# Four graph layers on one core: runs of records copied in 2 pieces of 1052 bytes instead of 13 of 160, and 18 copies a turn of the sort instead of 20

## The chip, the cores and the metric

One core of one Trainium2 chip runs the whole program in one launch. The metric is device time in microseconds (us), the median of several executions. The profile is of one further execution of the same program. In what follows SyncE (SP) issues most transfers, TensorE (PE) multiplies, VectorE is DVE, ScalarE is ACT and GpSimd is POOL.

## What is computed

Four graph layers run one after the other over the same graph of 12,500 nodes and 212,500 edges, each followed by a residual sum and a layer norm over 128 features:

```python
edge_index = jnp.stack([src, dst])          # src, dst: (212500,) int32, sorted by dst
x = _layernorm(x + _L0_gnn_ref(x, edge_index, ...))               # attention, messages summed by src
x = _layernorm(x + _L1_gnn_ref(x, edge_index, edge_attr_8, ...))  # 8 heads, softmax over edges of one src
x = _layernorm(x + _L2_gnn_ref(x, edge_index, ...))               # GATv2, softmax over edges of one dst
x = _layernorm(x + _L3_gnn_ref(x, edge_index, edge_weight, edge_attr_50, ...))  # filter, summed by dst
return x                                     # (12500, 128) f32
```

Every layer needs, for each edge, rows of one of its nodes, and then sums the results over all edges that share the other node. The first two layers sum by src, the last two by dst. The edges come sorted by dst.

## The kernel before, in words

The program is a row of stages (the calls in `build`, L2401 on). Each stage ends with a barrier for all engines (L209, L210), so the time that one stage loses or wins is lost or won by the whole.

The first stages prepare the edges. Nodes are grouped in 98 windows of 128. The edges of a window are cut into tiles of 128 slots, the last one of each window padded, which gives up to 1792 tiles (`TPC`). For the order by dst this needs no sort: a tile is a run of neighbouring records in the natural order.

- `natural_rows` (L446) writes one record of 4 words (src, dst, weight, nothing) for each edge to the DRAM table `rec_rows`. A leading end row comes before them and 130 (`RUN`) trailing end rows after them. It also fills `rec_by_src` with empty records.
- `padded_tiles` (L525) works out for each tile the number of its first record, `tile_row`.
- `sort_by_src` (L779) is the stage around the change. Its main work is to put the edges in order by src. It has 104 turns (`G`), each of 16 chunks (`CHUNKS`) of 128 edges. In a turn TensorE and VectorE find the rank of each edge among those of its src (four steps of four chunks), ScalarE copies the 8 edge weights of each edge into a record (L869), and GpSimd scatters the 16 chunks of records to `rec_by_src` with 16 indirect DMAs (L841). Records, weights and positions have two buffers, used in turn.
- On the side, SyncE gathers the runs for the order by dst. In each turn it first issues the load of the turn's weights (L824), and then copies runs of 130 records (128 and one neighbour on each side, 520 words, 2080 bytes) from `rec_rows` to `tile_rec`, from DRAM to DRAM (L441, in `copy_tiles`). The start of each run is a number in SBUF that SyncE loads into registers four at a time (L437, `STEP` = 4). There are 5 groups of 4, so 20 copies a turn and 2080 in all, for 1792 tiles. Nobody waits for the copies before the stage's end (`copied`, L832).
- `padded_slots` (L606) reads `tile_rec` with one DMA (L633) and makes the tables for the order by dst. `src_run_slots` (L703) does so for the order by src.

The order of the work in the sort is written out by hand, engine by engine. SyncE, ScalarE and GpSimd each run their own list in order. SyncE's list in a turn is: wait until the weights of the turn before last have been copied (the `until` in the turn, which frees the buffer), the weight load, and then 5 times the load of four starts and four copies. The next turn's weight load stands behind all 20 copies. ScalarE copies the weights into the records at the end of its turn, and its next turn's copies for TensorE (L855, L863) stand behind that. GpSimd starts the scatters of a turn when both ScalarE (`weights_ready`) and VectorE (`places_ready`) are through with it.

The first two turns, and the last two, are written out; those between are a loop over pairs of turns (`pairs_ahead`), in which the addresses of the copies' targets are computed in registers too.

A contiguous copy of n words is cut by the language into equal pieces, as many as the largest divisor of n up to 16: 520 words into 13 pieces of 160 bytes.

After the preparation come the passes over the edges (s0 to s4) and the node stages (n0 to n5), which the change doesn't touch.

Of the kernel before, what the change touches and what calls it, by code (L numbers as in the profile page):

```python
# [25 lines left out]
I32 = mybir.dt.int32  # L26
# [4 lines left out]
P = 128  # L31
# [4 lines left out]
STEP = 4  # L36
# [94 lines left out]
class Machine:  # L131


    def __init__(self, nc, args, N, G, NB):
        self.nc, self.args, self.N, self.G, self.NB = nc, args, N, G, NB
        self.T = CHUNKS * G
        self.F = G * P
        self.NT = -(-(-(-(N + 1) // P)) // NB) * NB
        self.NP = self.NT * P
        self.NI = self.NT // NB  # L140
        self.E = E = EDGES if 0 <= CHUNKS * G * P - EDGES < CHUNKS * P else CHUNKS * G * P
        self.GP = padded_groups(E, self.NT)
        self.TP = self.GP * CHUNKS
        self.TPC = -(-self.TP // P) * P
        assert self.TP >= self.T

        def dram(name, shape, dt=F32):
            return nc.dram_tensor(name, shape, dt).ap()
        T, NP = self.T, self.NP
        self.rec_by_src = dram("rec_by_src", (2 * P * self.TP + P, SREC), I32)  # L150

        self.x_now = dram("x_now", (NP, D))
        self.t_ssrc = dram("t_ssrc", (NP, H))
        self.t_own = dram("t_own", (NP, H))
        self.t_gat = dram("t_gat", (NP, D + 3 * H))

        self.t_kv = dram("t_kv", (NP, 2 * D))
        self.t_xl = dram("t_xl", (NP, D))
        self.t_h3 = dram("t_h3", (NP, D))
        TPC = self.TPC  # L160
        self.tile_win = [dram(f"tile_win{w}", (TPC, 1), I32) for w in range(2)]
        self.tile_row = dram("tile_row", (TPC, 1), I32)
        self.rec_rows = dram("rec_rows", (1 + T * P + RUN, 4), I32)
        self.attr_rows = dram("attr_rows", (args["edge_attr_50"].shape[0], T * P + P))
        self.attr_moved = nc.alloc_semaphore("attr_moved")
        self.copies = -(-TPC // (STEP * G))
        self.tile_rec = dram("tile_rec", (self.copies * G * STEP, RUN * 4), I32)
        self.place_rows = [dram(f"place_rows{w}", (TPC, P), BF16) for w in range(2)]
        self.flag_rows = [dram(f"flag_rows{w}", (TPC, 4 * P), BF16) for w in range(2)]
        self.open_tiles = [dram(f"open_tiles{w}", (2, TPC)) for w in range(2)]  # L170
        self.src_slots = dram("src_slots", (P, TPC), I32)
        self.cut_slots = dram("cut_slots", (P, TPC))

        sb = nc.alloc_sbuf_tensor
        self.ps = nc.alloc_psum_tensor("ps", [P, 8, 512], F32)
        self.ident = sb("ident", [P, P], F32)
        self.ident16 = sb("ident16", [P, P], BF16)
        self.lane = sb("lane", [P, 1], F32)
        self.column = sb("column", [P, P], F32)
        self.win_cnt = sb("win_cnt", [P, 2, 2], F32)  # L180


SREC = H + 2
RUN = P + 2
EDGES = 212500
LEAD = -(1 << 20)
TAIL = 1 << 20
# [244 lines left out]
                          ).then_inc(ahead_ready, 1)  # L432


def copy_tiles(m, sp, row, step, copied):

    _, starts = m.nc.values_load_multi_w_load_instructions(  # L437
        row[0:1, bass.ds(step * STEP, STEP)], engines=(sp.engine,), min_val=0, max_val=m.E,
        skip_runtime_bounds_check_because="padded_tiles clamps the starts")
    for t in range(STEP):  # L440
        sp.dma_start(m.tile_rec[bass.ds(step * STEP + t, 1), :],  # L441
                     m.rec_rows[bass.ds(starts[t], RUN), :].rearrange("r c -> (r c)").unsqueeze(0)
                     ).then_inc(copied, 16)


def natural_rows(m):  # L446

    nc, T, G, ps = m.nc, m.T, m.G, m.ps
    NS = -(-T // P)
    GS = P // CHUNKS  # L450
    with stage(m, "natural") as s:
# [1 line left out]
        weight = s.sb("weight", [P, T])  # L453
        fields = s.sb("fields", [P, 2, T])
        rows = s.sb("rows", [P, 2, P, 4], I32)
        ends = s.sb("ends", [1, RUN + 1, 4], I32)
        pad = s.sb("pad", [m.attr_rows.shape[0], P])
        none = s.sb("none", [P, m.TP // 8, SREC], I32)
        none_ready, none_out = s.sem("none_ready"), s.sem("none_out")
# [4 lines left out]
        with nc.Block() as block:  # L464
            @block.sync
            def _(sp):
                sp.dma_start(rec[:].rearrange("p t c -> p (t c)"), m.args["rec_by_dst"]).then_inc(rec_in, 16)
                sp.dma_start(weight[:], m.args["edge_weight"]).then_inc(rec_in, 16)
                sp.wait_ge(none_ready, 1)
                for n in range(8):  # L470
                    sp.dma_start(m.rec_by_src[0:P * m.TP, :].rearrange("(p t) c -> p (t c)", p=P)[
                        :, n * (m.TP // 8 * SREC):(n + 1) * (m.TP // 8 * SREC)],
                        none[:].rearrange("p t c -> p (t c)")).then_inc(none_out, 16)
                sp.wait_ge(ends_ready, 1)
                sp.dma_start(m.attr_rows[:, T * P:T * P + P], pad[:]).then_inc(ends_out, 16)
                sp.dma_start(m.rec_rows[0:1, :], ends[:, 0, :]).then_inc(ends_out, 16)
                for i in range(NS):
                    n = min(P, T - i * P) // CHUNKS
                    sp.wait_ge(kept, i + 1)
                    for g in range(n):  # L480
                        at = m.rec_rows[1:1 + T * P, :].rearrange("(j g p) c -> j g (p c)", g=G, p=P)[:, i * GS + g]
                        sp.dma_start(at, rows[g * CHUNKS:(g + 1) * CHUNKS, i % 2].rearrange("p s c -> p (s c)")
                                     ).then_inc(stored[i % 2], 16)
                for b in range(2):
                    sp.wait_ge(stored[b], 16 * sum(min(P, T - i * P) // CHUNKS for i in range(b, NS, 2)))
                sp.dma_start(m.rec_rows[1 + m.E:1 + m.E + RUN, :].rearrange("r c -> (r c)").unsqueeze(0),
                             ends[:, 1:RUN + 1, :].rearrange("o r c -> o (r c)")).then_inc(ends_out, 16)
                sp.wait_ge(ends_out, 48)
                sp.wait_ge(none_out, 16 * 8)

# [12 lines left out]
            @block.vector  # L503
            def _(dve):
                ch = Chain(dve, chain)
                ch.link(dve.memset(none[:], 0))
                dve.memset(none[:, :, 1:2], m.N).then_inc(none_ready, 1)
                ch.link(dve.memset(rows[:], 0))
                ch.link(dve.memset(pad[:], 0.0))
                ch.link(dve.memset(ends[:], 0))  # L510
                ch.link(dve.memset(ends[:, 0:1, 1:2], LEAD))
                dve.memset(ends[:, 1:RUN + 1, 1:2], TAIL).then_inc(ends_ready, 1)
                dve.wait_ge(rec_in, 32)
                dve.tensor_copy(fields[:].rearrange("p c t -> p t c"), rec[:]).then_inc(fields_ready, 1)
                for i in range(NS):
                    n = min(P, T - i * P)
                    dve.wait_ge(turned, i + 1)
                    if i >= 2:
                        dve.wait_ge(stored[i % 2], 16 * sum(min(P, T - k * P) // CHUNKS for k in range(i % 2, i, 2)))
                    dve.tensor_copy(rows[0:n, i % 2, :, 2].bitcast(F32), ps[0:n, i % 2, 2 * P:3 * P])  # L520
                    dve.tensor_copy(rows[0:n, i % 2, :, 0:2].rearrange("p s c -> p c s"),
                                    ps[0:n, i % 2, 0:2 * P].rearrange("p (c s) -> p c s", c=2)).then_inc(kept, 1)
# [83 lines left out]
def padded_slots(m):  # L606
# [3 lines left out]
    with stage(m, "slots") as s:  # L610
# [17 lines left out]
        with nc.Block() as block:  # L628
            @block.sync
            def _(sp):  # L630
                sp.dma_start(win_i[:].unsqueeze(2), m.tile_win[BY_DST].rearrange("(i p) c -> p i c", p=P),
                             allow_slow_non_contiguous=True).then_inc(moved, 16)
                sp.dma_start(rec[:], m.tile_rec[0:TPC, :].rearrange("(i p) c -> p i c", p=P)).then_inc(moved, 16)  # L633
                sp.wait_ge(rows_ready, 1)
                sp.dma_start(m.place_rows[BY_DST].rearrange("(i p) c -> p i c", p=P), place16[:]).then_inc(stored, 16)
                sp.dma_start(m.flag_rows[BY_DST].rearrange("(i p) c -> p i c", p=P),
# [142 lines left out]
def sort_by_src(m, next_rank):  # L779
# [5 lines left out]
    with stage(m, "sort") as s:  # L785
# [13 lines left out]
        tile_no, spare_row, pos = (s.sb(n, [P, CHUNKS]) for n in ("tile_no", "spare_row", "pos"))  # L799
        pos_i = s.sb("pos_i", [P, 2, CHUNKS], I32)  # L800
        rec_out = s.sb("rec_out", [P, 2, CHUNKS, SREC], I32)
        row = s.sb("row", [1, m.copies * G * STEP], I32)
        row_clear, row_in, copied = s.sem("row_clear"), s.sem("row_in"), s.sem("copied")
        rec_in, chain, spare, sent = s.sem("rec_in"), s.sem("chain"), s.sem("spare"), s.sems("sent", 2)
        weight_in = s.sems("weight_in", 2)
# [10 lines left out]
        with nc.Block() as block:  # L816
            @block.sync
            def _(sp):
                sp.dma_start(rec[:].rearrange("p t c -> p (t c)"), m.args["rec_by_dst"]).then_inc(rec_in, 16)

                def turn(g, par, first, last):

                    until(sp, weights_ready, g - 1)
                    sp.dma_start(weight[:, par], m.args["edge_attr_8"][:, bass.ds(g * (CHUNKS * H), CHUNKS * H)]  # L824
                                 ).then_inc(weight_in[par], 16)
                    for n in range(m.copies):
                        copy_tiles(m, sp, row, g * m.copies + n, copied)
                sp.wait_ge(row_clear, 1)
                sp.dma_start(row[:, 0:m.TPC], m.tile_row.rearrange("t c -> c t")).then_inc(row_in, 16)
                sp.wait_ge(row_in, 16)  # L830
                pairs_ahead(sp, G, turn)
                sp.wait_ge(copied, 16 * STEP * G * m.copies)  # L832

            @block.gpsimd
            def _(pool):
# [1804 lines left out]
```

## Time and profile before

| | us |
|---|---|
| median of 3 runs | 17348.72 (17347.87 to 17368.61) |
| profiled execution | 17363.06 |
| its span | 17360.7 |
| busy: PE, DVE, ACT, POOL | 11206.4, 10129.7, 3433.9, 10297.3 |
| the sort: first weight load to last copy issued | 946.5 to 3722.3 |

The profiled execution's own time, 17363.06 us, is 2.4 us more than its span, and 14.3 us more than the median of the runs. "Busy" counts neither register work nor the issuing of DMAs, so SyncE has no busy time at all; its issues are seen in the timeline and in the rows of a line, as "SPq". The page's slices show the sort as the stretch from slice 3 to slice 8, where the DMA engines move 7 GB/s and no engine is full.

### The profile page before, as it was taken

How to read it: one execution, taken by the hardware profiler on the slowest of the kernel's cores; microseconds unless marked ns; L12 is line 12 of the kernel's file. 1: busy time of each engine (PE TensorE's matmuls, PEld its weight loads, DVE VectorE, ACT ScalarE, POOL GpSimd, SP SyncE). 2: the span in 40 equal slices, each digit the busy share in tenths (PEclk: the TensorE clock that was granted, in tenths of full speed). 3: DMA queues.
4: the chain of work that ended last, by engine and by line, in shares of the span. 5: the costliest groups of instructions: out<-in, count | busy, mean ns of one | idle time of the engine just before them, and what ended most of it. 6: DMA issues, size and time to landing. Idle time of an engine off the chain costs nothing. (4 is left out here: it accounts for less than half of the span.)

```text
span 17360.7 us, 346659 instructions
## 1 busy us (share of the span) xinstructions
PE 11206.4 (65%) x79557; PEld 9537.5 (55%) x79558; DVE 10129.7 (58%) x34846; ACT 3433.9 (20%) x9473; POOL 10297.3 (59%) x10474
## 2 busy tenths in 40 slices
PE   5644444426777766666467877735888872777774
PEld 4644434425666656666456766624766662555553
DVE  4566666653444455555666666676666667555555
ACT  0011111101111111111022222201222221333332
POOL 0056666637777767777356666603777760777771
PEclk6566666655555555555589999957999995788887
DMA  3200000021111133333444444512232233333333
GB/s 106 64 13 7 7 7 7 7 51 36 35 37 35 37 75 91 91 90 90 81 117 124 125 126 125 118 35 58 77 78 77 77 75 65 96 97 97 98 97 55
DMA packets 1393492, 1209.75 MB, mean 70 GB/s; under 512 B 510492, under 2 KB 1244992, under 8 KB 1391558
## 3 DMA queue, kind: packets, MB, share of 16 engines
q0 software_dynamic: 391168, 614.74, 15.6%
q1 hardware_dynamic: 778374, 491.75, 10.8%
q10 hardware_dynamic: 223808, 101.62, 2.1%
q8 instruction: 59, 0.97, 0.0%
q14 instruction: 83, 0.68, 0.0%
HBM read 1119.77 MB, written 134.17 MB: 72 GB/s over the span
## 5 line engine op out<-in xcount | busy, mean ns | idle before, releaser
L1148 POOL DMA_INDIRECT s_rows<-t_xl,s_rec x1760 | 1727.7, 982 | 1351.7 <-DMA s_rec<-src_slots 617.0
L1148 POOL DMA_INDIRECT s_rows<-t_kv,s_rec x1760 | 1721.1, 978 | 1125.9 <-issue 516.5
L841 POOL DMA_INDIRECT rec_by_src<-sort_rec_out,sort_pos_i x1664 | 1716.8, 1032 | 1085.8 <-ACT sort_rec_out L869 525.7
L2074 POOL DMA_INDIRECT s_rows<-t_h,s_idx x1760 | 1713.9, 974 | 966.3 <-issue 528.7
L1741 POOL DMA_INDIRECT s_rows<-t_ssrc,s_idx x1760 | 1691.9, 961 | 715.7 <-issue 535.4
L1524 POOL DMA_INDIRECT s_rows<-t_gat,s_rec x1760 | 1721.9, 978 | 597.8 <-issue 535.1
L1426 DVE TENSOR_TENSOR acc<-acc,ps 128x136 f32 (+1 forms) x3520 | 1050.6, 298 | 687.5 <-PE ps L1311 209.7
L1311 PE MATMUL ps<-s_msg,s_sel 128*128 128x136 f32 (+1 forms) x7040 | 1091.3, 299 | 370.8 <-DVE acc L1426 141.0
L901 PE MATMUL ps<-next_rank,sort_hiT 98*128 98x128 f32 x3328 | 626.6, 346 | 1021.0 <-ACT sort_hiT L855 1019.1
L1248 PE MATMUL ps<-s_hot,own 128*128 128x128 bf16 x10560 | 1251.0, 231 | 0.1
L1311 PEld LDWEIGHTS ps<-s_msg,s_sel 128*128 128x128 f32 x7040 | 921.0, 195 | 480.3 <-issue 290.7
L901 PEld LDWEIGHTS ps<-next_rank,sort_hiT 98*128 98x128 f32 x3328 | 533.6, 244 | 1135.6 <-ACT sort_hiT L855 1077.7
L1248 PEld LDWEIGHTS ps<-s_hot,own 128*128 x10560 | 968.2, 101 | 187.0 <-issue 1.0
L1288 PE MATMUL ps<-s_edge,s_block 128*128 128x128 f32 x7040 | 1048.6, 295 | 0.0
L1564 PE MATMUL ps<-s_own,s_hot 128*128 x5280 | 577.6, 183 | 708.3 <-DVE s_hot L1603 707.8
L1564 PEld LDWEIGHTS ps<-s_own,s_hot 128*128 128x128 bf16 x5280 | 497.1, 109 | 850.4 <-issue 748.9
L2121 PE MATMUL ps<-s_attr,s_w 50*128 50x512 f32 x880 | 607.3, 776 | 536.1 <-DMA s_attr<-attr_rows 495.6
L2193 DVE TENSOR_TENSOR acc<-acc,ps 128x128 f32 x1760 | 504.8, 287 | 764.2 <-PE ps L2156 548.8
L1434 DVE TENSOR_TENSOR s_edge<-ps,s_edge 128x512 f32<-128x512 f32 x880 | 602.2, 684 | 590.7 <-ACT s_edge L1169 312.2
L1583 PE MATMUL ps<-s_msg,s_sel 128*128 128x128 f32 x3520 | 893.6, 435 | 76.3 <-issue 47.9
L1288 PEld LDWEIGHTS ps<-s_edge,s_block 128*128 128x128 f32 x7040 | 923.4, 204 | 11.1
L1583 PEld LDWEIGHTS ps<-s_msg,s_sel 128*128 128x128 f32 x3520 | 799.8, 332 | 103.8 <-issue 103.5
(404 smaller groups left out, 25453.6 us busy)
## 6 DMA issues: line engine op xcount, KB each, us to landing
s_place<-place_rows SPq DMA_DIRECT2D x2200, 128.0 KB
s_attr<-attr_rows SPq DMA_DIRECT2D x1760, 25.0 KB
s_flags<-flag_rows SPq DMA_DIRECT2D x330, 128.0 KB
attr_rows<-in_edge_attr ACTq DMA_DIRECT2D x16, 2600.0 KB
tile_rec<-rec_rows SPq DMA_DIRECT2D x2080, 2.0 KB
s_rows<-t_ssrc,s_idx POOLq DMA_INDIRECT x1760
s_rows<-t_gat,s_rec POOLq DMA_INDIRECT x1760
s_rows<-t_kv,s_rec POOLq DMA_INDIRECT x1760
```

Of the source, the lines that this page charges most:

```text
L841: pool.indirect_dma_start(out=m.rec_by_src, out_offset=bass.IndirectOffsetOnAxis(ap=pos_i[:, par, t:t + 1], axis=0), in_=rec_out[:, par, t ...
L901: ins = pe.matmul(ps[:, 6 + b % 2, t * P:(t + 1) * P], hiT[0:NT, b % 2, t * P:(t + 1) * P], next_rank[0:NT, :], start=True, stop=True)
L1148: pool.indirect_dma_start(out=rows[:, i, t, :], out_offset=None, in_=table, in_offset=bass.IndirectOffsetOnAxis(ap=other, axis=0)).then_in ...
L1248: ins = pe.matmul(out, own3[:, bass.ds(at[t], 1), n, :].rearrange("p o c -> p (o c)"), hot[:, slot % 2, t, :], start=attn and n == 0, stop ...
L1288: ins = pe.matmul(scores, block[:, (CHUNKS - 1 - j) * H:(CHUNKS - 1 - j) * H + P], edge[:, i % 2, t * P:(t + 1) * P], start=j == 0, stop=j ...
L1311: ins = pe.matmul(sums(t), sel[:, slot, t, :], msg[:, slot % 2, t, :], start=True, stop=True)
L1426: dve.tensor_tensor(spot, spot, sums(t), ALU.add).then_inc(added, 1)
L1524: pool.indirect_dma_start(out=rows[:, i, t, :], out_offset=None, in_=m.t_gat, in_offset=bass.IndirectOffsetOnAxis(ap=rec[:, i // SLOTS, (i ...
L1564: ins = pe.matmul(ps[:, b % 2, t * H:(t + 1) * H], hot[:, b % 2, t, :], own3[:, bass.ds(at[t], 1), n, :].rearrange("p o c -> p (o c)"), st ...
L1583: ins = pe.matmul(ps[:, 5 + i % 2, t * P:(t + 1) * P], sel[:, i % 2, t, :], msg[:, i % 2, t, :], start=True, stop=True)
L1741: pool.indirect_dma_start(out=rows[:, i, t, :], out_offset=None, in_=m.t_ssrc, in_offset=bass.IndirectOffsetOnAxis(ap=idx[:, i // SLOTS, a ...
L2074: pool.indirect_dma_start(out=rows[:, i, t, :], out_offset=None, in_=m.t_h3, in_offset=bass.IndirectOffsetOnAxis(ap=idx[:, i // SLOTS, (i ...
```

## The change

The run that is copied for each tile becomes 526 words instead of 520 (`RUN_WORDS = 2 * 263`). The language cuts 526 words into 2 pieces of 1052 bytes. The last 6 words are read from the records behind the run and are not used. The end rows of `rec_rows` are 2 more, so that the last run stays inside the table. A row of `tile_rec` becomes 526 words, and `padded_slots` reads the first 520 of each.

The number of copies a turn is now the number of tiles over the number of turns, rounded up: 1792 / 104 gives 18, in groups of 4, 4, 4, 4 and 2, where it was rounded up to 5 whole groups of four. In all there are 1872 copies instead of 2080.

```diff
-        self.copies = -(-TPC // (STEP * G))
-        self.tile_rec = dram("tile_rec", (self.copies * G * STEP, RUN * 4), I32)
+        self.copies = -(-TPC // G)
+        self.tile_rec = dram("tile_rec", (self.copies * G, RUN_WORDS), I32)
...
-def copy_tiles(m, sp, row, step, copied):
+def copy_tiles(m, sp, row, first, n, copied):
 
     _, starts = m.nc.values_load_multi_w_load_instructions(
-        row[0:1, bass.ds(step * STEP, STEP)], engines=(sp.engine,), min_val=0, max_val=m.E,
+        row[0:1, bass.ds(first, n)], engines=(sp.engine,), min_val=0, max_val=m.E,
         skip_runtime_bounds_check_because="padded_tiles clamps the starts")
-    for t in range(STEP):
-        sp.dma_start(m.tile_rec[bass.ds(step * STEP + t, 1), :],
-                     m.rec_rows[bass.ds(starts[t], RUN), :].rearrange("r c -> (r c)").unsqueeze(0)
-                     ).then_inc(copied, 16)
+    flat = m.rec_rows.rearrange("r c -> (r c)")
+    for t in range(n):
+        sp.dma_start(m.tile_rec[bass.ds(first + t, 1), :],
+                     flat[bass.ds(starts[t] * 4, RUN_WORDS)].unsqueeze(0)).then_inc(copied, 16)
...
-                sp.dma_start(rec[:], m.tile_rec[0:TPC, :].rearrange("(i p) c -> p i c", p=P)).then_inc(moved, 16)
+                sp.dma_start(rec[:], m.tile_rec[0:TPC, 0:RUN * 4].rearrange("(i p) c -> p i c", p=P)).then_inc(moved, 16)
...
-        row = s.sb("row", [1, m.copies * G * STEP], I32)
+        row = s.sb("row", [1, m.copies * G], I32)
...
-                    for n in range(m.copies):
-                        copy_tiles(m, sp, row, g * m.copies + n, copied)
+                    for n in range(0, m.copies, STEP):
+                        copy_tiles(m, sp, row, g * m.copies + n, min(STEP, m.copies - n), copied)
...
-                sp.wait_ge(copied, 16 * STEP * G * m.copies)
+                sp.wait_ge(copied, 16 * G * m.copies)
```

In `natural_rows` the tile of end rows, its fill and its store grow from `RUN` to `RUN + 2` rows.

## Rows read from the trace of the kernel before

**Rows 1.** Busy time by stretch: start:end, length, engines (instructions), PE clock, DMA, GB/s.
```profile
3000.00:3500.00 500.00, 229.76 (x1651) 204.39 (x1651) 334.84 (x1578) 68.05 (x171) 307.81 (x300) 0.68 0.05 7
```

**Rows 2.** Waits from 940 to 3725: who for whom, us in total, times, longest.
```profile
ACT sort_rec_out L869 <- DMA sort_weight<-in_edge_attr: 1555.1, 100, 16.0
...
DVE sort_same L959 <- PE ps L901: 717.3, 98, 8.2
...
POOL rec_by_src L841 <- ACT sort_rec_out L869: 525.7, 98, 6.7
```

**Rows 3.** Waits of SyncE's queue, same stretch; its longest.
```profile
SPq L824 <- DMA sort_row<-tile_row: 3.8, 1, 3.8
```

**Rows 4.** Timeline of SyncE: start, length, line, operation; equal neighbours merged.
```profile
946.49 0.35 SPq L824 DMA_DIRECT2D sort_weight<-in_edge_attr  x1
...
971.52 0.59 SPq L824 DMA_DIRECT2D sort_weight<-in_edge_attr  x1
...
2010.31 4.08 SPq L441 DMA_DIRECT2D tile_rec<-rec_rows  x4
2015.11 0.34 SPq L824 DMA_DIRECT2D sort_weight<-in_edge_attr  x1
2016.46 24.93 SPq L441 DMA_DIRECT2D tile_rec<-rec_rows  x20
...
2068.62 0.34 SPq L824 DMA_DIRECT2D sort_weight<-in_edge_attr  x1
...
3699.56 23.48 SPq L441 DMA_DIRECT2D tile_rec<-rec_rows  x20
```

**Rows 5.** Lines 441 and 437: issue in ns (least/median/most), first and last start.
```profile
L441 SPq DMA_DIRECT2D tile_rec<-rec_rows x2080: 782/797/1025, 947.6 to 3722.3; - x190
...
L437 SPq TENSOR_LOAD <-sort_row x520: 466/692/967, 946.9 to 3718.3; - x174
```

**Rows 6.** Same view, the weight load.
```profile
L824 SPq DMA_DIRECT2D sort_weight<-in_edge_attr x104: 340/341/1404, 946.5 to 3698.3; - x104
```

**Rows 7.** Same view, two loads of later stages: 64 bytes; 50 rows.
```profile
L1106 SPq DMA_DIRECT2D s_win_pe<-tile_win x220: 248/249/288, 8780.0 to 14325.1; - x110
...
L2062 SPq DMA_DIRECT2D s_attr<-attr_rows x1760: 286/287/4390, 14782.7 to 17063.9; - x196
```

**Rows 8.** DMA queues from 2016 to 2042.5: packets, MB, share of the engines.
```profile
q1 hardware_dynamic: 664, 0.11, 2.4%
```

**Rows 9.** Busy time of GpSimd alone in five stretches, first scatter to first scatter.
```profile
974.92:996.18 21.26, 16.38 (x16) 0.74 0.05 6
996.18:1018.73 22.55, 17.67 (x16) 0.76 0.06 10
...
sum 109.68, POOL 85.30; mean POOL 17.06
```

**Rows 10.** Waits from 964 to 1096.
```profile
POOL rec_by_src L841 <- issue: 26.5, 87, 0.3
```

**Rows 11.** Timeline of GpSimd: its first scatter, one of a middle turn, its last.
```profile
974.92 1.17 POOL L841 DMA_INDIRECT rec_by_src<-sort_rec_out,sort_pos_i  x1 [56.03 <-DVE sort_pos_i L975]
...
2010.28 1.46 POOL L841 DMA_INDIRECT rec_by_src<-sort_rec_out,sort_pos_i  x1 [0.30 <-issue]
...
3720.52 0.96 POOL L841 DMA_INDIRECT rec_by_src<-sort_rec_out,sort_pos_i  x1 [0.30 <-issue]
```

**Rows 12.** Waits from 3720 to 3760, the stage after the sort.
```profile
DVE slots_base L666 <- DMA slots_rec<-tile_rec: 12.9, 1, 12.9
```

**Rows 13.** Timeline of SyncE from 810 to 816, in natural_rows.
```profile
809.95 3.77 SPq L471 DMA_DIRECT2D rec_by_src<-natural_none  x7
813.77 0.91 SPq L475 DMA_DIRECT2D attr_rows<-natural_pad  x1
814.72 1.23 SPq L476 DMA_DIRECT2D rec_rows<-natural_ends  x1
```

**Rows 14.** Groups from 940 to 3725: count, busy us, mean ns, idle before and its releaser.
```profile
L841 POOL DMA_INDIRECT rec_by_src<-sort_rec_out,sort_pos_i x1664 | 1716.8, 1032 | 1085.8 <-ACT sort_rec_out L869 525.7 <-issue 503.7 <-DVE sort_pos_i L975 56.3
```

More of the change, by code:

```diff
@@ L162, in __init__ @@
         self.tile_row = dram("tile_row", (TPC, 1), I32)
-        self.rec_rows = dram("rec_rows", (1 + T * P + RUN, 4), I32)
+        self.rec_rows = dram("rec_rows", (1 + T * P + RUN + 2, 4), I32)
         self.attr_rows = dram("attr_rows", (args["edge_attr_50"].shape[0], T * P + P))
         self.attr_moved = nc.alloc_semaphore("attr_moved")
-        self.copies = -(-TPC // (STEP * G))
-        self.tile_rec = dram("tile_rec", (self.copies * G * STEP, RUN * 4), I32)
+        self.copies = -(-TPC // G)
+        self.tile_rec = dram("tile_rec", (self.copies * G, RUN_WORDS), I32)
         self.place_rows = [dram(f"place_rows{w}", (TPC, P), BF16) for w in range(2)]
@@ L184 @@
 RUN = P + 2
+RUN_WORDS = 2 * 263
 EDGES = 212500
@@ L455, in natural_rows @@
         rows = s.sb("rows", [P, 2, P, 4], I32)
-        ends = s.sb("ends", [1, RUN + 1, 4], I32)
+        ends = s.sb("ends", [1, RUN + 3, 4], I32)
         pad = s.sb("pad", [m.attr_rows.shape[0], P])
@@ L485, in _ @@
                     sp.wait_ge(stored[b], 16 * sum(min(P, T - i * P) // CHUNKS for i in range(b, NS, 2)))
-                sp.dma_start(m.rec_rows[1 + m.E:1 + m.E + RUN, :].rearrange("r c -> (r c)").unsqueeze(0),
-                             ends[:, 1:RUN + 1, :].rearrange("o r c -> o (r c)")).then_inc(ends_out, 16)
+                sp.dma_start(m.rec_rows[1 + m.E:1 + m.E + RUN + 2, :].rearrange("r c -> (r c)").unsqueeze(0),
+                             ends[:, 1:RUN + 3, :].rearrange("o r c -> o (r c)")).then_inc(ends_out, 16)
                 sp.wait_ge(ends_out, 48)
@@ L511, in _ @@
                 ch.link(dve.memset(ends[:, 0:1, 1:2], LEAD))
-                dve.memset(ends[:, 1:RUN + 1, 1:2], TAIL).then_inc(ends_ready, 1)
+                dve.memset(ends[:, 1:RUN + 3, 1:2], TAIL).then_inc(ends_ready, 1)
                 dve.wait_ge(rec_in, 32)
```

## The prediction

> **What bounds the kernel now.** The edit lies in the sort, so I read that stretch by itself. The table by stretches [rows 1] shows that inside the sort no engine is full: VectorE is busy 67% of the time, GpSimd 62%, TensorE 46%, the DMA engines 5%. So something that is not counted as busy sets the pace, and the waits say what [rows 2]. ScalarE waits 1555 us for the turn's weights to land, 100 times in 104 turns. Behind that wait stand TensorE, VectorE (717 us behind the rank look-up) and GpSimd (526 us behind the record copy). The weights are loaded by SyncE, and SyncE's own queue waits for almost nothing, at the longest 3.8 us, once, before the first turn [rows 3]. SyncE's timeline [rows 4] shows the rest: a weight load, then 20 run copies for 25 us, then at once the next weight load. From the load at 2015.11 to the one two turns on, at 2068.62, it is 53.51 us, a turn of 26.76; 104 of them are 2783 us, and from the first load at 946.5 to the end of SyncE's last copy at 3723 it is 2776. SyncE's instruction stream is the bound. The transfers themselves aren't: 20 copies, one weight load and 16 scatters keep the DMA engines 5% busy.
>
> The stage ends at a barrier for all engines, so what the sort loses the program loses, one for one, and the page's chain of the end (the last nodes stage) has no bearing.
>
> **What SyncE's turn is made of.** A run copy holds SyncE 797 ns in the median, 2080 times; a load of the starts 692 ns, 520 times [rows 5]; a weight load 341 ns [rows 6]. Per turn: 20 x 0.797 = 15.9 us for the copies, 5 x 0.69 = 3.5 us for the loads of starts, 0.34 us for the weights; the other 7.0 us are address registers, loop code and gaps. Four copies in a row take 4.08 us [rows 4], so the pitch is (4.08 - 0.80) / 3 = 1.09 us, of which 0.30 us is between two copies.
>
> **The change part by part.**
>
> *Two copies less.* The loads of starts stay five, since 18 is 4+4+4+4+2. Taken out are two copies with their gaps. With c for the issue time of one copy the new turn of SyncE is 26.76 - 20 x 0.797 - 2 x 0.30 + 18c = 10.2 + 18c. (The last load brings two values instead of four; I give that nothing; it can't be worth more than its 0.69.)
>
> *c, the issue time of a copy in two pieces.* No row shows a copy from DRAM to DRAM of another form, so c has to be bounded. From below by the one-piece copy of 64 bytes, 249 ns [rows 7]. From above, in normal running, by today's 797: fewer pieces, same two register addresses. Between them lie a load of 50 rows with a register address, 287 ns, and a weight load of 128 pieces, 341 [rows 6, 7]. None of these knows a price like 797, though they have from 1 to 128 pieces. What the run copy has alone is thirteen pieces, and both ends in DRAM. If thirteen (a count that spreads over neither sixteen nor ten engines) is what costs, two pieces fall back to the other rows, and c is some 0.25 to 0.35. If the DRAM ends cost, only what each engine adds is saved: from one piece to 128 the issue goes from 249 to 341, 6 ns for each of up to sixteen engines, 11 x 6 = 0.07 us, and c is 0.73. I take 0.30, near the three rows of other forms, and keep 0.25 to 0.80.
>
> What the DMA records show of the pieces: in one turn [rows 8] queue 1 has 664 packets, which is 20 x (13 data + 13 semaphore writes) + 128 + 16. So a copy runs on as many engines as it has pieces. The Trainium skill, page "DMA: Bandwidth & Descriptors", section "Why a DMA increments its semaphore by 16 and not by 1", states the same, a divisor up to 16, and adds that the issuing engine itself writes what is missing to 16. By that rule SyncE would make up 14 instead of 3, which speaks against the change. The rows take the point away: the one-piece copies, which would have 15 to make up, are the cheapest of all.
>
> *GpSimd's floor.* SyncE's turn would be 10.2 + 18 x 0.30 = 15.6 us, and it no longer decides. Next is GpSimd, with 16 scatters a turn. The first turns show its own pace, because SyncE, 25.0 us a turn there [rows 4], still had two turns of lead: five stretches from one turn's first scatter to the next last 21.26 to 22.55 us, sum 109.68, mean 21.94 [rows 9]. In them it waited for nothing but its own issue, 26.5 us in 87 gaps [rows 10]. VectorE with its TensorE waits is below: 26.76 less 717.3 / 98 = 7.3 us of starvation is 19.4 us. That is 2.5 us under GpSimd, and two-turn buffers lie between them.
>
> Break-even: SyncE stays the bound only if 10.2 + 18c > 21.94, c > 0.65.
>
> *The sum.* The first scatter starts at 974.9, the last at 3720.5 [rows 11]. The first doesn't move, since the weights of turn 0 are loaded ahead of any copy. 104 x 21.94 = 2281.7, less the last gap of 0.3: GpSimd ends at 3256 instead of 3720.5 + 0.96 = 3721.5. That is 465 us. It now waits for its last scatters and drains; SyncE's end comes earlier, so this tail stays as it is. 17363.1 (the profiled execution) - 465 = 16898. That execution was 14.3 us above the median of 17348.7, so for a median I expect 16884 and round to 16885.
>
> *Edits at nothing.* The end rows grow by two and their VectorE fills by some 10 ns, beside the table fill of rec_by_src. The clear of the start row is shorter. The read of tile_rec after the sort has rows 2104 bytes apart instead of 2080, same pieces: VectorE waits 12.9 us for it [rows 12], and I give it +-1 us. The longer copies read 24 bytes more than is used, which costs no piece.
>
> **The rivals.**
>
> 1. *The issue time is the instruction's, not the pieces'* (c 0.65 to 0.80). For it: DRAM to DRAM is seen nowhere else, and 797 is very even (782 to 1025). Against: 249 to 341 for all others. At c = 0.73 the turn is 23.3, 3.4 x 104 = 356 us less: 16993. At c = 0.797 only the two copies go: 24.5, 2.2 x 104 = 230, giving 17119. The same section of that page has, in its comparison with earlier generations, one cycle count per copy instruction whatever its pieces. By that the latter end would come out; the trace's spread from 249 to 797 ns doesn't agree with one number, and the chance below rests on the rows.
>
> 2. *SyncE is held back by its two engines: slower than before.* With two pieces every copy goes to the same two engines, with over six times the bytes in a piece, where thirteen shared it. SyncE's issue can be long when its engines are full: behind eight fills of 128 x 8800 bytes, issued in some 0.5 us each, a 50-piece store held it 0.91 us and a 16-byte one 1.23 us [rows 13]. It decides from 10.2 + 18c = 26.76, c = 0.92. At c = 1.0 the turn is 28.2 and the time 17363 + 150 - 14 = 17500; at 1.23 it is 32.3 and 17925. Against it: a turn's 36 pieces of 1 KB are 38 KB in over 20 us, while each of those fills was 1.1 MB.
>
> 3. *GpSimd is slower when VectorE is never starved.* Most scatters take 0.96 us, but some that run beside VectorE's wide comparisons 1.46 [rows 11]. That is already in the first five turns, the slowest of which is 22.55: 0.6 x 104 = 63 us back, 16947. On the other side, 16 x (1.032 + 0.305) = 21.4 us with the sort's mean scatter [rows 14] gives 57 us more: 16827. This is the width of my forecast, not a case of its own.
>
> **How the numbers follow.** GpSimd as the bound (c under 0.65): 0.60, at 16885, its own range 16825 to 16947. Rival 1: 0.29, from there to 17120. Rival 2: 0.07. Between 17120 and no change, from mixtures: 0.04. The range for 8 in 10 is 16825 to 17125. Less than 0.2% (35 us, about what a measurement can tell): 0.02, from the last case and the start of rival 2; slower 0.06; faster 0.92.
>
> **What would show it.** Right: the run copy's issue at 0.25 to 0.35 us; ScalarE's wait for the weights gone; GpSimd's turns at 21.4 to 22.5 us with "issue" its only idle time; SyncE's queue now waiting, at its wait for the weight copy; queue 1 with about 216 packets a turn (18 x 4 + 144). Rival 1: copies above 0.65 us, SyncE's queue still without waits, ScalarE still waiting for weights. Rival 2: copies above 0.92 us. The forecast is wrong altogether if copies are short and the turn is still above 23 us; then VectorE's chain or the landing of scatters sets it.

## The result and the profile after

Timed against the kernel before, the changed kernel takes 16934.67 us in the median of four runs (16930.95 to 16944.58), and the kernel before 17352.57 (17347.87 to 17368.61). The ratio is 0.9758, 95% interval 0.9742 to 0.9775: 418 us faster. The forecast was 16885, its range 16825 to 17125. The profiled execution after took 16944.58 us around a span of 16942.3; before it was 17363.06 around 17360.7.

| us | before | after | difference |
|---|---|---|---|
| span of the profiled execution | 17360.7 | 16942.3 | -418.4 |
| first scatter of the sort to the end of the last | 2746.6 | 2299.6 | -447.0 |
| all else | 14614.1 | 14642.7 | +28.6 |

Of the 50 us by which the forecast was too low, 18 are in the sort (447 instead of 465). 29 lie outside of it, where I had costed the edits at nothing. The remaining 4 or so are the distance from the profiled execution to the median: 9.9 us after, where I had carried over 14.3 from before.

The issue times, in the view of [rows 5, 6] (ns: least/median/most, then first and last start), and the same view of the loads of starts in two turns of the middle, one after the other:

```profile
L443 SPq DMA_DIRECT2D tile_rec<-rec_rows x1872: 584/607/825, 942.3 to 3265.7; - x188
L438 SPq TENSOR_LOAD <-sort_row x520: 463/872/1390, 941.6 to 3263.7; - x174
L825 SPq DMA_DIRECT2D sort_weight<-in_edge_attr x104: 336/341/384, 941.2 to 3244.6; - x104
...
L438 SPq TENSOR_LOAD <-sort_row x5: 467/704/873, 2015.5 to 2033.2; - x5
...
L438 SPq TENSOR_LOAD <-sort_row x5: 865/1265/1274, 2036.6 to 2056.5; - x5
```

A run copy fell from 797 to 607 ns, not to 300. The loads of starts, which I had taken as unchanged, rose from 692 to 872 ns in the median, and not evenly: in one turn they take 704 ns, in the next 1265. The weight load is what it was. SyncE's timeline [rows 4] now reads:

```profile
2015.00 0.34 SPq L825 DMA_DIRECT2D sort_weight<-in_edge_attr  x1
2016.21 19.64 SPq L443 DMA_DIRECT2D tile_rec<-rec_rows  x18
2036.07 0.34 SPq L825 DMA_DIRECT2D sort_weight<-in_edge_attr  x1
2037.86 21.28 SPq L443 DMA_DIRECT2D tile_rec<-rec_rows  x18
2059.83 0.34 SPq L825 DMA_DIRECT2D sort_weight<-in_edge_attr  x1
```

From weight load to weight load the turns last 21.07 and 23.76 us, by turns through the whole sort, 22.42 in the mean. Of the 2.7 us between them 2.3 are the loads of starts; the kernel before already had 0.5 of such a difference (26.51 and 27.00).

The waits between 940 and 3310 [rows 2, 3] (who for what: us in total, times, longest), and GpSimd's group in the view of [rows 14]:

```profile
ACT sort_rec_out L870 <- DMA sort_weight<-in_edge_attr: 787.0, 72, 13.0
...
POOL rec_by_src L842 <- issue: 520.2, 1633, 2.2
...
DVE sort_same L960 <- PE ps L902: 184.9, 63, 4.9
...
ACT sort_rec_out L870 <- DMA rec_by_src<-sort_rec_out,sort_pos_i: 150.1, 26, 7.5
...
POOL rec_by_src L842 <- ACT sort_rec_out L870: 45.2, 29, 2.3
...
SPq L825 <- DMA sort_row<-tile_row: 4.2, 1, 4.2
```

```profile
L842 POOL DMA_INDIRECT rec_by_src<-sort_rec_out,sort_pos_i x1664 | 1733.8, 1042 | 621.0 <-issue 520.2 <-DVE sort_pos_i L976 55.6 <-ACT sort_rec_out L870 45.2
```

The reader is to see a sort with two bounds close together. GpSimd's wait for the record copy fell from 525.7 to 45.2 us, so it runs nearly without a pause: 1733.8 busy + 520.2 issue + 45.2 = 2299.2 of the 2299.6 us. But ScalarE still waits for weights, 787 us in 72 waits, and SyncE's queue still waits for nothing once the sort runs. A run copy with half its time gone would have shown the opposite on both. The same waits by halves give the order, first from 969 to 2200, then from 2400 to 3250:

```profile
ACT sort_rec_out L870 <- DMA sort_weight<-in_edge_attr: 257.2, 25, 12.9
...
ACT sort_rec_out L870 <- DMA rec_by_src<-sort_rec_out,sort_pos_i: 150.1, 26, 7.5
...
ACT sort_rec_out L870 <- DMA sort_weight<-in_edge_attr: 429.0, 38, 13.0
...
POOL rec_by_src L842 <- ACT sort_rec_out L870: 35.2, 21, 2.3
```

In the first half ScalarE also waits 26 times for scatters to give its buffer back: GpSimd is the later one. In the second half that wait is gone, and GpSimd waits for ScalarE instead, which waits for SyncE. The starts of GpSimd's turns agree: the first 48 turns last 21.94 us in the mean, the next 52 last 22.34. SyncE's first three turns had been short (19.7, 21.5 and 21.6 us), and this lead was used up at about the middle. The kernel with nine forms of a copy, below, bears this out: its extra copies start SyncE's turns 28 us later, its first scatter comes only 3 us later, and with less lead its turns last 22.54 us in the mean and its sort 2341.3.

GpSimd's first and last scatter [rows 11], and queue 1 in two of SyncE's turns [rows 8]:

```profile
969.49 1.17 POOL L842 DMA_INDIRECT rec_by_src<-sort_rec_out,sort_pos_i  x1 [55.27 <-DVE sort_pos_i L976]
...
3268.11 0.96 POOL L842 DMA_INDIRECT rec_by_src<-sort_rec_out,sort_pos_i  x1 [0.30 <-issue]
```

```profile
q1 hardware_dynamic: 432, 0.21, 2.1%
```

432 packets in two turns are 216 a turn, as forecast from 18 x 4 + 144. The read of tile_rec behind the sort [rows 12] is waited for 12.5 us, before 12.9.

### The profile page after: what moved, and what is told of

Its sections match the earlier page's. It is cut to its first block and busy times, and to the rows that moved or that the text cites. A ratio compares the mean times of both kernels' runs of the same rounds, so it can differ in the third digit from the quotient of the medians.

```text
span 16942.3 us, 345835 instructions
## 1 busy us (share of the span) xinstructions
PE 11214.8 (66%) x79557; PEld 9538.9 (56%) x79558; DVE 10133.7 (60%) x34846; ACT 3438.5 (20%) x9473; POOL 10337.0 (61%) x10474
## 5 line engine op out<-in xcount | busy, mean ns | idle before, releaser
L842 POOL DMA_INDIRECT rec_by_src<-sort_rec_out,sort_pos_i x1664 | 1733.8, 1042 | 621.0 <-issue 520.2
```

What stands on the lines that cost most here:

```text
L842: pool.indirect_dma_start(out=m.rec_by_src, out_offset=bass.IndirectOffsetOnAxis(ap=pos_i[:, par, t:t + 1], axis=0), in_=rec_out[:, par, t ...
```

## The experiments

The theory after the result had four parts. Most of a copy's price lies in having both ends in DRAM, and only a part in the pieces. The loads of starts are long because with 18 starts a turn every other turn's starts lie 8 bytes off a multiple of 16. GpSimd's floor is near 22 us. And outside of the sort something small is lost. The rivals: the loads are long because of what the two-piece copies do to the queue, and SyncE's price a copy is one for the form, whatever its pieces.

**The count alone.** Eighteen copies a turn, still in thirteen pieces:

```
-RUN_WORDS = 2 * 263
+RUN_WORDS = 4 * RUN
```

> 18 copies a turn as in the changed kernel, but of 520 words in 13 pieces. My theory: SyncE's instruction stream is the bound, and its loads of the starts are longer because a turn's starts now begin 18 words apart, so that in every second turn they are off a 16-byte boundary. Then the copies issue in 0.80 us, the loads of a turn cost 4.6 us (as in the changed kernel) and not 3.3 (as before), the turn is 26.76 - 2 x 1.10 + 1.33 = 25.9 us, and the time 17352 - 0.87 x 104 = 17262. Rival: the loads are longer because of the copies in two pieces. Then they are back at 0.69 us, the turn is 24.6 and the time 17124.

**The pieces alone.** Twenty copies a turn, in two pieces:

```
-        self.copies = -(-TPC // G)
+        self.copies = STEP * -(-TPC // (STEP * G))
```

> 20 copies a turn as before, in 5 groups of 4, but of 526 words in 2 pieces. My theory: the copies issue in 0.61 us, the loads of the starts, all on 16-byte boundaries again, in 0.69 us, the turn is 26.76 - 20 x 0.19 = 22.96 us, and the time 17352 - 3.80 x 104 = 16957. Rival (the copies in two pieces lengthen the loads): 1.33 us more a turn, 24.3, and 17095.

Measured: the count alone 17297.02 us, ratio 0.9959 (0.9945 to 0.9973), 68 us less than the kernel before timed beside it, where 90 were expected; the pieces alone 16965.53, ratio 0.9768 (0.9752 to 0.9785), 400 less, and 8.5 above the expected time. The copies and loads of the count alone, then of the pieces alone:

```profile
L443 SPq DMA_DIRECT2D tile_rec<-rec_rows x1872: 782/802/1169, 947.3 to 3635.2; - x188
L438 SPq TENSOR_LOAD <-sort_row x520: 469/873/1399, 946.6 to 3633.0; - x174
```

```profile
L443 SPq DMA_DIRECT2D tile_rec<-rec_rows x2080: 584/607/825, 945.0 to 3309.1; - x190
L438 SPq TENSOR_LOAD <-sort_row x520: 458/702/982, 944.3 to 3305.8; - x174
```

The long loads come with the count, in either form of copy: 4.62 us a turn in the first, 3.30 in the second, 3.27 before and 4.61 after. The rival that the copies stretch them is out. Of the 1.33 us more, the trace of the changed kernel gives some 1.15 to the four-word loads of every other turn and 0.18 to the load of two words, which takes 0.87 us where one of four took 0.70. The two copies taken away save 2.2 us a turn and the loads take 1.33 back. So the count alone shortened the sort by 87.5 us (2659.1), where without the longer loads it would be 2.2 x 104 = 229. The pieces alone shortened it by 406.6 (2340.0): 20 x 0.19 = 3.8 us a turn on SyncE, 395 in all. The last 40 us of the change's 447 are those of the count on top of the pieces.

**The starts aligned.** Everything of the change kept, but each turn's starts in a row of 20 words, and loaded four at a time:

```
-        row = s.sb("row", [1, m.copies * G], I32)
+        PITCH = STEP * -(-m.copies // STEP)
+        row = s.sb("row", [1, G, PITCH], I32)
...
-                sp.dma_start(row[:, 0:m.TPC], m.tile_row.rearrange("t c -> c t")).then_inc(row_in, 16)
+                sp.dma_start(row[:, 0:full, 0:m.copies], m.tile_row[0:full * m.copies, :].rearrange("(g n) c -> c g n", n=m.copies)
+                             ).then_inc(row_in, 16)
```

> The changed kernel, with the starts laid 20 words apart for each turn in SBUF (18 of them used) and 5 loads of four words, so that every load is on a 16-byte boundary. My theory: the loads cost 3.3 us a turn instead of 4.6, SyncE's turn would be 22.42 - 1.33 = 21.1 us, which is under GpSimd's own pace, so the bound passes to GpSimd: turns of 21.5 to 22.2 us, none of ScalarE's waits for the weights left, time 16935 - 0.48 x 104 = 16885 (16860 to 16905). Rival: GpSimd or VectorE already sets the turn of 22.4 us in the changed kernel. Then nothing moves, 16935. Second rival: SyncE's stream has another cost that fills the gap, then ScalarE's waits stay.

Measured: 16942.66 us, ratio 0.9752 (0.9736 to 0.9769). The time missed the expectation by 58 us; the mechanism did not. Its loads, then its waits and GpSimd's group:

```profile
L438 SPq TENSOR_LOAD <-sort_row x520: 457/702/982, 947.9 to 3197.0; - x174
L443 SPq DMA_DIRECT2D tile_rec<-rec_rows x1872: 585/617/777, 948.6 to 3198.8; - x188
```

```profile
ACT sort_rec_out L876 <- DMA rec_by_src<-sort_rec_out,sort_pos_i: 577.9, 98, 7.8
...
POOL rec_by_src L848 <- issue: 526.5, 1662, 1.9
...
SPq L827 <- ACT sort_rec_out L876: 43.0, 44, 3.0
```

```profile
L848 POOL DMA_INDIRECT rec_by_src<-sort_rec_out,sort_pos_i x1664 | 1759.1, 1057 | 582.6 <-issue 526.5 <-DVE sort_pos_i L982 56.2
```

The loads are back at 702 ns (3.30 us a turn), and with them everything that the prediction had named for a sort bound by GpSimd is there: no wait of ScalarE for weights, its waits for scatters in their place, SyncE's queue held back 44 times at the wait for the weight copy, and 1759.1 + 526.5 = 2285.6 us of GpSimd in a sort of 2285.8. That is 103 turns of 22.0 us and a last one. The sort is only 14 us shorter than the changed kernel's. My expectation had taken 22.42 us as the pace of all 104 turns of the changed kernel, when for the first half it was GpSimd's 21.94 already. Of these 14 us the timed median shows nothing, for this kernel spent 14654.3 us outside of the sort. Timed again on another chip, below, it came out 32 us under the changed kernel, more than the 10.5 us by which its sort was shorter there.

**Nine forms of a copy.** Before the turns of the sort, 54 more copies on SyncE's queue, six of each form, among them:

```
+                for i in range(6):
+                    tried(m.spare_rows[i:i + 1, 0:526], flat[:, 0:526])
...
+                for i in range(12, 18):
+                    tried(m.spare_rows[i:i + 1, 0:528], flat[:, 0:528])
...
+                for i in range(6):
+                    tried(spare_sb[:, i, 0:526], flat[:, 0:526])
```

> The changed kernel with, ahead of the first turn of the sort, six copies each of nine forms, and five loads each of eight forms, whose results nobody uses; it adds work and leaves none out. It measures SyncE's time for each form. DRAM to DRAM with fixed addresses: 526 words (2 pieces), 520 (13), 528 (16), 521 (1). DRAM to SBUF: 526, 520, 528. SBUF to DRAM: 526, 520. Theory A, the time belongs to both ends in DRAM plus 17 ns for each piece: DRAM to DRAM 0.59, 0.61, 0.78 and 0.83 us for 1, 2, 13 and 16 pieces, with SBUF at one end 0.25 to 0.33 for all. Theory B, the time belongs to addresses held in registers at both ends: then all forms here, having fixed addresses, are at 0.25 to 0.35. Theory C, it belongs to counts of pieces other than 1, 10 and 16: then 13 and 2 pieces are long wherever they go, 1 and 16 short. Loads of starts: four words on a 16-byte boundary 0.47 us, four words 8 bytes off it 1.04, four words 4 bytes off it 1.0 to 1.3, two words on it 0.6 to 0.7; one, three, six and eight words are open. The time of the whole is some 50 us above the changed kernel's.

One execution, 16994.53 us. In order, by stretches of the view of a line: 526 words in two pieces, 520 in thirteen, 528 in sixteen, 521 in one, all DRAM to DRAM at fixed addresses (each x7 has one copy of the form before it); then DRAM to SBUF, and SBUF to DRAM:

```profile
L843 SPq DMA_DIRECT2D spare_rows<-rec_rows x6: 544/545/707, 943.6 to 946.7; - x6
...
L843 SPq DMA_DIRECT2D spare_rows<-rec_rows x7: 544/727/812, 946.7 to 951.3; - x7
...
L843 SPq DMA_DIRECT2D spare_rows<-rec_rows x6: 559/586/599, 952.4 to 955.5; - x6
...
L843 SPq DMA_DIRECT2D spare_rows<-rec_rows x7: 534/535/625, 955.5 to 959.1; - x7
...
L843 SPq DMA_DIRECT2D sort_spare_sb<-rec_rows x18: 243/244/416, 959.7 to 964.8; - x18
...
L843 SPq DMA_DIRECT2D spare_rows<-sort_row x12: 243/245/252, 965.0 to 968.2; - x12
```

A copy with one end in SBUF holds SyncE 244 ns, one with both ends in DRAM 535 to 545 with one or two pieces: the second DRAM end costs 0.29 us. All copies with an end in SBUF went as one piece: the queue has 28 packets for 14 of them. So it is one piece against one piece that gives the 0.29 us, and what several pieces cost with an end in SBUF isn't measured. From one piece to thirteen it is 0.19 us more, but sixteen pieces cost only 586 ns, 0.05 more than one. So the price isn't so much a piece; thirteen pieces of 160 bytes are dear where sixteen of 132 are not, and by what isn't shown. In the loop of the sort, with register addresses at both ends, 545 is 607 and 727 is 797 or so, 60 to 70 ns more. Some 10 of them go with the target's register: in the changed kernel's two last turns, which are written out with fixed targets, a copy takes 596 ns. That the rest is the source's register is likely, but no run takes it apart. The rival of one price for the form, whatever its pieces, is out. Loads of starts at other offsets and lengths were also written into this kernel, but nothing used their values and the compiled program doesn't hold them. Which of them are long beside those seen isn't measured.

**The 29 us outside of the sort.** Between the two profiled executions the other stages agree within some 3 us each; only the five passes over the edges differ, by 31.5 us from barrier to barrier (11925.2 before, 11956.7 after). Two tables in DRAM changed their size: rec_rows has two rows more, and tile_rec has 1872 rows of 526 words in place of 2080 of 520. So: the kernel before once more; the kernel before with rec_rows two rows longer; the changed kernel with both tables at their sizes of before; and that together with the aligned starts.

```
-        self.rec_rows = dram("rec_rows", (1 + T * P + RUN + 2, 4), I32)
+        self.rec_rows = dram("rec_rows", (1 + T * P + RUN, 4), I32)
...
-        self.tile_rec = dram("tile_rec", (self.copies * G, RUN_WORDS), I32)
+        self.tile_rec = dram("tile_rec", (-(-TPC // (STEP * G)) * G * STEP * RUN * 4,), I32)[0:self.copies * G * RUN_WORDS].rearrange(
+            "(t c) -> t c", c=RUN_WORDS)
```

> The kernel before, once more, for a profile on the same chip as its neighbours here. In the changed kernel's profile the sort is 447 us shorter, but the stages outside of it take 14643 us instead of 14614, and so do they (14628 to 14654) in three of its variants. If that is the changed kernel's own, this profile has 14614 outside of the sort again. If the first profile of before was a lucky one, it has 14630 or more.

> The kernel before with two rows more in the table rec_rows, which shifts what lies behind it in DRAM by 32 bytes; nothing else. Theory placement (the gathers of the edge passes are slower since tables lie elsewhere): some 15 to 30 us slower, 17370 to 17385. Rival (it is no matter of placement): same as before within 0.05%.

> The changed kernel with the two DRAM tables rec_rows and tile_rec of exactly the size before (the end rows fit without the two extra ones, and the runs use the first 985 thousand of 1082 thousand words). Theory placement: the stages outside of the sort are back at before's, so 20 to 30 us less, ratio to before 0.974 to 0.9745. Rival: same as the changed kernel, ratio 0.9758.

> The same sizes of before, with the starts of a turn 20 words apart so that every load is on a 16-byte boundary. GpSimd sets the turn. Theory placement: e3_aligned less 25 to 40 us, ratio to before 0.973 to 0.974. Rival: as e3_aligned, 0.9752.

Measured: before again 17366.41 in one execution, 14617.3 outside of the sort; rec_rows longer 17369.6, ratio 1.0 (0.9991 to 1.0009), where 15 to 30 us more were expected if its place counted; sizes of before 16923.71, ratio 0.9741 (0.9728 to 0.9754); with aligned starts 16915.53, ratio 0.9736 (0.9723 to 0.975). Then the four variants of the change on one chip, each timed five times:

> The changed kernel, e6, e3 and e7 side by side on one chip, to tell two things apart that lay in different sittings: what the sizes of the two tables do (this against e6, e3 against e7) and what the boundary of the loads does (this against e3, e6 against e7). If the sizes matter, e6 is 10 to 35 us below this kernel and e7 as much below e3. If the difference lay between the sittings, both pairs are equal within 8 us. This kernel: ratio to before 0.9755 to 0.976.

> The changed kernel with the tables' sizes of before (e6): below e9 by 10 to 35 us if sizes matter, equal within 8 us if not. The sort itself as long as e9's, 2300 us, either way.

> The kernel e3 (loads on 16-byte boundaries, the changed kernel's sizes): sort 8 to 14 us shorter than e9's, and the time 8 to 14 us below it, since GpSimd's own turns are 22.0 us; the 50 us that I expected of it first are not to be had.

> The kernel e7 (both): below e10 by 8 to 14 us for the loads, below e11 by as much as e10 is below e9 for the sizes. Ratio to before 0.9735 if sizes matter, 0.975 if not.

| | median us (least to most) | ratio to before | sort | outside |
|---|---|---|---|---|
| changed kernel | 16945.31 (16934.82 to 16947.16) | 0.9754 (0.9741 to 0.9768) | 2300.1 | 14643.1 |
| sizes of before | 16926.65 (16920.31 to 16938.44) | 0.9747 (0.9734 to 0.9760) | 2300.5 | 14617.4 |
| aligned starts | 16913.19 (16907.84 to 16922.42) | 0.9737 (0.9724 to 0.9751) | 2289.6 | 14630.6 |
| both | 16909.27 (16905.86 to 16919.62) | 0.9736 (0.9723 to 0.9750) | 2286.2 | 14619.5 |

Over all profiled executions the time outside of the sort separates by the size of tile_rec, though the two groups touch. With a tile_rec at least as large as before's it is 14609.6 to 14629.6 us (eight executions of five kernels, mean 14619.5). With a smaller one it is 14630.6 to 14654.3 (six executions, mean 14643.7). The two rows of rec_rows do nothing: 14609.6. So the smaller table goes with some 24 us, of which the means of the five edge passes hold 17 (11940.0 and 11957.3). But one kernel alone spreads as far: the aligned one took 14654.3 and 14630.6, and the passes of the kernel before took 11925.2 and, profiled again, 11943.6. The timed pairs on one chip are less clear still: restoring the sizes gives 18.7 us on the changed kernel, within the 10 to 35 expected, and 3.9 on the aligned one, where as much was expected, and in both pairs the ranges overlap. The starts aligned gave 32 us where 8 to 14 were expected. That the size of tile_rec, or the place that it gives to the tables allocated behind it, has an effect is possible; it isn't settled, and by what it would work wasn't shown.

The best version is the last, 16909.27 us: 36 us under the changed kernel on the same chip, and the ranges don't meet; the aligned starts alone give 32 of them. One of its waits shows that SyncE isn't the bound in it:

```profile
SPq L828 <- ACT sort_rec_out L877: 43.5, 44, 3.0
```

## Why the prediction came out as it did

**The bound before: right. The bound after: right for half of the sort.** SyncE's instruction stream set the sort's pace, and taking time out of it took time off the program nearly one for one: 3.8 us a turn from the pieces alone is 395 us, and the sort lost 406.6. GpSimd was to set the pace afterwards, and it did so only to about the middle. Of the forecast's five signs two came: turns between 21.4 and 22.5 us with hardly a pause but "issue" (45.2 us of other waits), and 216 packets a turn. The issue of 0.25 to 0.35 us, the end of ScalarE's wait for weights and the waiting of SyncE's queue did not; the last two came only with the starts aligned.

**c, the copy's issue time: wrong by a factor of two.** I took 0.30, "near the three rows of other forms", and it was 0.607. The rows had one end in SBUF, all of them, and this was named as the open point. The copies of fixed addresses put numbers to it: 0.29 us for the second DRAM end and 0.06 for what the sort's copies have beyond fixed addresses are what the 249 ns row lacked. Thirteen pieces were dear too (0.19 us), so the price was shared by the forecast's reason and rival 1's. The measured 0.607 lies just below rival 1's start at 0.65. Choosing the low end of a range of 0.25 to 0.80 changed the forecast so little only because the time is flat in c up to the break-even. That is luck as far as c goes: 0.607 is 0.04 us short of the break-even of 0.65.

**"The loads of starts stay five", costed at nothing: wrong, and this is the step that moved the bound.** Their number stayed, their price didn't: 3.27 to 4.61 us a turn. 18 words are 72 bytes, so every other turn begins 8 bytes off a multiple of 16; a load of four words there takes 1.27 us instead of 0.70, and the one of two words 0.87 wherever it lies. The formula 10.2 + 18c gave 21.1 us at the measured c, under GpSimd's floor; with 1.33 more it is 22.4, and 22.42 was measured.

**GpSimd's floor of 21.94 us: right.** Its first 48 turns last 21.94, and with SyncE out of the way the sort's turns last 22.0. It starved VectorE less, and the scatter's mean rose from 1032 to 1057 ns, as far as the first turns had shown. Rival 3's lower end, 21.4 us from the mean scatter of a sort in which VectorE idles, wasn't reached.

**The sum: 447 instead of 465 us in the sort.** From about the middle on SyncE at 22.42 us was later than GpSimd. Over the first 103 turns the mean is 22.13 instead of 21.94, 20 us more, and the last turn was 2 us shorter than a whole one: 18.

**The edits at nothing: +29 us outside of the sort, not forecast.** I had looked at the two edited stages, which cost nothing indeed (12.5 us against 12.9 at the read of tile_rec), and not at stages that only share the DRAM with the resized table. How much of the 29 is the smaller table's, and how much the spread of single executions (up to 24 us for one kernel), stays open.

**Rival 2, two engines that hold SyncE back: refuted.** A copy in two pieces takes at the most 825 ns, in the sort 607 in the median, and 545 when its addresses are fixed, against 727 for thirteen pieces. SyncE waits for no data of these copies at all. The packets are as forecast, 216 a turn. By the Trainium skill's rule that the prediction cites, a divisor of 2 in place of 13 leaves SyncE more to make up, which isn't seen in its time: two pieces cost 10 ns more than one and 182 less than thirteen.

## What to carry to other kernels

Price a copy on the issuing engine by its form, both ends and the number of pieces, and where the trace has no row of that form, measure six copies of it before the loop. When a count in a loop changes, look at everything that is strided by it: here two copies fewer saved 2.2 us a turn and shifted the register loads by 8 bytes, which took 1.3 back. And once two engines are within half a microsecond of each other, a saving on one is worth only the distance to the other.

## What the runs showed of the hardware

- A copy of some 2 KB in one piece holds SyncE 244 ns with one end in SBUF and 535 with both in DRAM; there, two pieces take 545, thirteen 727 and sixteen 586. In the sort's loop, with register addresses at both ends, it is 60 to 70 more. The Trainium skill, page "DMA: Bandwidth & Descriptors", section "Why a DMA increments its semaphore by 16 and not by 1", has one cycle count a copy for earlier generations; the spread of 244 to 802 ns here doesn't agree with a single number.
- A load of four words from SBUF into registers takes 0.70 us on SyncE (0.47 as the first of a turn), and 1.27 (1.04) where it begins 8 bytes off a multiple of 16, counted from the start of its tile; two words 0.87 at either place.
- GpSimd issues 16 indirect scatters of 128 records in 22.0 us in the mean beside a busy VectorE when it waits for nothing else (single turns 20.2 to 23.7), and in 19.9 us in the last turn of each sort, when VectorE has finished.
- Everything outside of the sort took some 24 us of 14620 (0.16%) more in the mean of the executions in which one DRAM table was 9 or 10% smaller (1872 rows for 2080); timed pairs on one chip gave 18.7 and 3.9 us, and two executions of one kernel differed by as much as 23.7. That the table is the cause isn't settled.
